# A twelve-sublayer decoder: quantised weights made inside an attention, feed-forward and cross-attention loops cut into tiles and quads

### What is the reference?

```python
# layer 1 feed-forward: top 4 of 16 experts (capacity 128), plus a shared gated network, inner width 352
# layer 2 attention: 16 query heads on 4 key heads of 128, window 32 and 4 sink tokens
# layer 2 cross-attention
scores = coef * (Q @ K.T)                       # K = V = ctx_2048
thr = top_k(scores, 54)[..., -1:]
att = softmax(where(scores < thr, -inf, scores))
out = (att @ V) @ W_o.T
# layer 2 feed-forward, inner = 704: every operand quantised to 8 bits by row
q = round(v / scale) * scale;  scale = max(abs(v), axis=-1) / 127
gate, up = split(q(x) @ q(w_gate_up).T);  out = q(silu(gate) * up) @ q(w_down).T
# layer 3 feed-forward, inner = 1024: weights ternary by row (scale = mean(abs(w))), activations 8 bits
out = bitlinear(gelu(bitlinear(x, w1)), w2)
```

### Which lines change?

The weights of both quantised feed-forward layers are made in the 4-key-head attention: after each of its tiles 1 to 12 VectorE does one of scaling, dividing, rounding, on weights loaded both by row and transposed into `ctx_tok`, which is reloaded after them. The feed-forward loops are unrolled, with products three tiles ahead, statistics inside the loop and the first 12 tiles normalised before the last ones are done; the output is stored by quads there. The cross-attention runs in five groups of tiles. In the expert layer one weight matrix is loaded a layer earlier, the order of its loads and of the shared network's pieces is changed, and a restoring load is left out.

```diff
 # expert layer, SyncE
             for n in range(4):
+                if n == 2:
+                    sp.wait_ge(fetched[RING - 1], 16)
                 sp.dma_start(wgu[:, e].rearrange("p e c h n -> p (e c h n)"), d["l1f_wgu"][n]).then_inc(w_loaded[n], 16)
-                sp.dma_start(wd0[:, e, :].rearrange("p e n -> p (e n)"), d["l1f_wd0"][n]).then_inc(w_loaded[n], 16)
...
 # 4-key-head attention, SyncE
+            for m, (wt, part, outs, n) in enumerate(matrices):
+                k = outs // 128
+                if m:
+                    sp.wait_ge(s["w_quantised"], m)
+                sp.dma_start(staged[:, 0:k * n], d[f"{wt.name}_w{part}"]).then_inc(s["wr_loaded"], 16)
+                sp.wait_ge(s["w_scaled"], m + 1)
+                sp.dma_start(wt.spread[part - 1].rearrange("a (p k) -> p a k", p=128), scales[:, :, 0:k]).then_inc(s["w_spread"], 16)
+                sp.dma_start(staged[:, 0:chunked(wt, part) * outs], d[f"{wt.name}_w{part}T"]).then_inc(s["wt_loaded"], 16)
+                sp.wait_ge(s["w_spread"], 16 * (m + 1))
+                sp.dma_start((wt.row1 if part == 1 else wt.row2)[:], wt.spread[part - 1][0:1, :].broadcast_to([128, outs])).then_inc(s["w_rows"], 16)
+                sp.dma_start(inverse[:, 0:outs], wt.spread[part - 1][1:2, :].broadcast_to([128, outs])).then_inc(s["w_rows"], 16)
...
 # 4-key-head attention, VectorE
-            tiles(v, step)
+            for i in range(B):
+                step(i, i == 0, i == B - 1)
+                if 1 <= i <= 3 * len(matrices):
+                    (weight_scales, weight_divided, weight_rounded)[(i - 1) % 3]((i - 1) // 3)
...
 # cross-attention
+    GROUPS = ((0, 4), (4, 8), (8, 12), (12, 14), (14, 16))
...
+            for n in range(len(GROUPS)):
+                select(n)
+                if n:
+                    stats(*GROUPS[n - 1])
+                if n == len(GROUPS) - 1:
+                    moments(0, EARLY)
+                    normalise(0, EARLY, 1)
+            stats(*GROUPS[-1])
+            moments(EARLY, B)
+            normalise(EARLY, B, 2)
...
 # quantised feed-forward, SyncE
+            if not g.turn_next:
+                for t0, t1 in ((0, 4), (4, 8), (8, 12), (12, 16)):
+                    sp.wait_ge(s["ln_out"], t1)
+                    sp.dma_start(g.out[t0:t1].rearrange("b s d -> s b d"), g.x[:, t0:t1, :]).then_inc(s["stored"], 16)
+                sp.wait_ge(s["stored"], 64)
...
 # quantised feed-forward, TensorE
+            for i in range(B):
+                t = i % 2
+                if i >= 2:
+                    pe.wait_ge(s["back_made"], i - 1)
+                pe.wait_ge(s["hq_done"], i + 1)
+                for k, n in enumerate(W2):
+                    mm = nc.tensor.transpose(bits[6 + t][0:n, k * 128:(k + 1) * 128], hq[t][:, k * 128:k * 128 + n], g.identb[:])
+                mm.then_inc(s["h_turned"], 1)
+                if i + 3 < B:
+                    up(i + 3)
+                pe.wait_ge(s["h_turned_out"], i + 1)
+                for k, n in enumerate(W2):
+                    mm = nc.tensor.matmul(down_bank[t], hqT[t][0:n, k, :], wt.q2T[0:n, k, :], start=k == 0, stop=k == C2 - 1)
+                mm.then_inc(s["down"], 1)
...
 # quantised feed-forward, VectorE
+            for q in range(QUADS):
+                quad(q)
             scale_up(0)
-            pairs(v, step)
-            v.wait_ge(s["added"], B + PAIR)
-            dve_norm(v, g, s["ln_stats"], s["ln_mean"], s["ln_sqrt"], s["ln_out"])
+            scale_up(1)
+            for i in range(B):
+                scale_inner(i)
+                if i + 2 < B:
+                    scale_up(i + 2)
+                if i >= 1:
+                    scale_down(i - 1)
+                if i >= 2:
+                    stats(i - 2)
+                if i == EARLY + 2:
+                    moments(0, EARLY)
+            invert(0, EARLY, 1)
+            normalise(0, GROUP)
+            scale_down(B - 1)
+            normalise(GROUP, EARLY)
+            stats(B - 2)
+            stats(B - 1)
+            moments(EARLY, B)
+            invert(EARLY, B, 2)
+            normalise(EARLY, B)
```

More of the change, by code:

```diff
@@ L2102, in _ @@
             for q in range(1, QUADS):
-                for k in range(3):
-                    shared_in(3 * q + k)
+                for n in range(max(3 * q, 4), 3 * q + 3):
+                    shared_in(n)
                 shared_out(q - 1)
@@ L2282, in stats @@
                     dve_stats(v, g, t, added, s["ln_stats"])
[L2284 to L2292, removed]
+            shared_mid(4)
+            shared_mid(5)
+            add_shared(0)
+            v.wait_ge(s["sh_done"], 2)
+            shared_mid(6)
+            add_routed(0)
+            shared_mid(7)
+            shared_mid(8)
+            add_shared(1)
+            v.wait_ge(s["sh_done"], 4)
+            shared_mid(9)
+            add_routed(1)
+            shared_mid(10)
             add_routed(2)
-            add_shared(2)
+            shared_mid(11)
             add_routed(3)
             stats(0, 8, (s["chain"], count[0]))
-            stats(8, 12, (s["sh_done"], 6))
+            add_shared(2)
+            stats(8, EARLY, (s["sh_done"], 6))
             moments(0, EARLY)
+            normalise(0, 8, 1)
             add_shared(3)
-            stats(12, 16, (s["sh_done"], 8))
+            stats(EARLY, B, (s["sh_done"], 8))
             moments(EARLY, B)
-            normalise(0, EARLY, 1)
+            normalise(8, EARLY, 1)
             normalise(EARLY, B, 2)
@@ L2335, in layer2_attention @@
         SHARE = HEADS // KV
+        staged = g.mem[:].rearrange("p b d -> p (b d)")
+        inverse = L.sb("inverse", [128, 1408])
+        scales = L.sb("scales", [128, 2, 11])
+        matrices = [(wt, part, (wt.up, D)[part - 1], (D, wt.inner)[part - 1]) for wt in g.quantised for part in (1, 2)]
         block = L.block()
@@ L2449, in step, with weight_scales @@
                     add(i - 1)
+            def weight_scales(m):
+                wt, part, outs, n = matrices[m]
+                k = outs // 128
+                scale, data = scales[:, 0, 0:k], staged[:, 0:k * n].rearrange("p (k n) -> p k n", n=n)
+                v.wait_ge(s["wr_loaded"], 16 * (m + 1))
+                if wt.ternary:
+                    V.tensor_reduce(scale, data, AX.X, ALU.add, apply_absolute_value=True).then_inc(s["w_summed"], 1)
+                    v.wait_ge(s["w_summed"], m + 1)
+                    V.tensor_scalar(scale, scale, 1.0 / n, 1e-5, ALU.mult, ALU.max).then_inc(s["w_floored"], 1)
+                else:
+                    V.tensor_reduce(scale, data, AX.X, ALU.max, apply_absolute_value=True).then_inc(s["w_summed"], 1)
+                    v.wait_ge(s["w_summed"], m + 1)
+                    V.tensor_scalar(scale, scale, 1.0 / 127.0, 1e-8, ALU.mult, ALU.max).then_inc(s["w_floored"], 1)
+                v.wait_ge(s["w_floored"], m + 1)
+                V.reciprocal(scales[:, 1, 0:k], scale).then_inc(s["w_scaled"], 1)
@@ new lines, in weight_divided, with weight_rounded @@
+            def weight_divided(m):
+                wt, part, outs, n = matrices[m]
+                data = staged[:, 0:chunked(wt, part) * outs].rearrange("p (c m) -> p c m", m=outs)
+                v.wait_ge(s["wt_loaded"], 16 * (m + 1))
+                v.wait_ge(s["w_rows"], 32 * (m + 1))
+                V.tensor_tensor(data, data, bc(inverse[:, 0:outs], 1, chunked(wt, part)), ALU.mult).then_inc(s["w_divided"], 1)
+            def weight_rounded(m):
+                wt, part, outs, n = matrices[m]
+                data = staged[:, 0:chunked(wt, part) * outs].rearrange("p (c m) -> p c m", m=outs)
+                into = wt.q1T if part == 1 else wt.q2T
+                v.wait_ge(s["w_divided"], m + 1)
+                if wt.ternary:
+                    V.tensor_scalar(data, data, ROUND, -ROUND, ALU.add, ALU.add).then_inc(s["w_rounded"], 1)
+                    v.wait_ge(s["w_rounded"], m - 1)
+                    V.tensor_scalar(into[:], data, -1.0, 1.0, ALU.max, ALU.min).then_inc(s["w_quantised"], 1)
+                else:
+                    V.tensor_scalar(into[:], data, ROUND, -ROUND, ALU.add, ALU.add).then_inc(s["w_quantised"], 1)
@@ L2585, in _ @@
[L2585 to L2593, removed]
@@ L2604, in _ @@
[L2604 to L2612, removed]
+            pe.wait_ge(s["wq_loaded"], 16)
@@ new lines, in _ @@
+            for q in range(QUADS):
+                for m in range(DC):
+                    n = q * DC + m
+                    if n >= 2:
+                        pe.wait_ge(s["q_out"], n - 1)
+                    for c in range(DC):
+                        mm = nc.tensor.matmul(ps[:, n % 2, :], wq[:, c, m * 128:(m + 1) * 128], g.xT[:, c, q * 512:(q + 1) * 512],
+                                              start=c == 0, stop=c == 1)
+                    mm.then_inc(s["queries"], 1)
+                pe.wait_ge(s["q_out"], DC * q + DC)
+                if q >= 2:
+                    pe.wait_ge(s["sc_out"], q - 1)
```

(210 more changed lines are left out.)

368 lines of the change are left out of this document (146 added, 222 removed).

### What did one profiled run look like?

The page is one execution under the profiler, slowest core; times in us unless marked ns, Lnnn a source line. Parts: engine busy times, 40 slices in busy tenths (PEclk is TensorE's granted clock), DMA queues, the critical chain, the costliest instruction groups (busy, mean ns, idle before and its releaser), DMA issues. The chain is left out here.

```text
span 2933.1 us, 45191 instructions
## 1 busy us (share of the span) xinstructions
PE 2248.4 (77%) x18630; PEld 1725.2 (59%) x18679; DVE 1900.4 (65%) x3121; ACT 1283.9 (44%) x1627; POOL 353.7 (12%) x161
## 2 busy tenths in 40 slices
PE   7975278999999999997138789999953457877643
PEld 4654146777777767777124579999933224554422
DVE  5765677778887788875882434334437785773676
ACT  4642155666666666664422133333321343443144
POOL 0000012222232222320115000000000011000000
PEclk9987689999999999998569899999986679997867
DMA  3000121122121221222125400000000000000000
GB/s 131 1 1 12 23 64 49 54 75 55 49 54 56 73 55 50 53 60 72 61 82 146 166 23 0 0 0 0 0 8 1 30 0 24 2 1 15 1 29 29
DMA packets 159610, 117.72 MB, mean 40 GB/s; under 512 B 116176, under 2 KB 146000, under 8 KB 153680
## 3 DMA queue, kind: packets, MB, share of 16 engines
q1 hardware_dynamic: 156368, 110.99, 12.3%
q0 software_dynamic: 3072, 4.33, 0.9%
HBM read 97.64 MB, written 17.64 MB: 39 GB/s over the span
## 5 line engine op out<-in xcount | busy, mean ns | idle before, releaser
L1447 DVE SCALAR_TENSOR_TENSOR ctx_chan<-l1a_raw,l1a_cw,ctx_chan 128x1024 f32<-128x1024 f32 x192 | 230.8, 1275 | 19.5 <-ACT ctx_chan L1298 18.5
L1060 PE MATMUL banks<-x_chan,l1a_wp 128*128 128x512 f32 x512 | 230.6, 604 | 5.0 <-DMA l1a_wp<-in_l1a_wp_dram 5.0
L1024 POOL TENSOR_TENSOR l1a_sq<-ctx_chan 128x1024 f32<-128x1024 f32 x16 | 152.3, 9517 | 356.7 <-ACT ctx_chan L1302 356.7
L1060 PEld LDWEIGHTS banks<-x_chan,l1a_wp 128*128 128x128 f32 x512 | 98.1, 194 | 116.9 <-issue 110.8
L2475 PE MATMUL banks<-x_chan,l2a_wq 128*128 (+1 forms) x1024 | 124.2, 282 | 9.5 <-ACT l2a_ready L2378 4.9
L2475 PEld LDWEIGHTS banks<-x_chan,l2a_wq 128*128 128x128 f32 x1024 | 122.6, 198 | 11.4 <-issue 5.6
L1097 PE MATMUL banks<-l1a_wo,l1a_oT 128*128 128x256 f32 x512 | 121.8, 387 | 0.0
L1045 POOL TENSOR_TENSOR l1a_al<-l1a_aT,l1a_outer 128x1024 f32<-128x1024 f32 x32 | 74.8, 2359 | 327.2 <-DVE l1a_aT L1507 327.2
L2496 PE MATMUL banks<-l2a_wo,l2a_oT 128*128 128x256 f32 x512 | 113.2, 379 | 1.2 <-ACT l2a_oT L2402 1.2
L96 PE MATMUL banks<-ident,x_tok 128*128 128x128 f32 x288 | 56.8, 360 | 74.5 <-DVE x_tok L134 58.5
L1068 PE MATMUL banks<-l1a_wz,x_chan 128*128 128x256 f32 x512 | 113.7, 380 | 0.0
(11 more groups left out here) (604 smaller groups left out, 5908.2 us busy)
## 6 DMA issues: line engine op xcount, KB each, us to landing
ctx_tok<-l1a_rows_mem SPq DMA_DIRECT2D x16, 1024.0 KB, 6.6
l1a_sq<-l1a_norm_mem SPq DMA_DIRECT2D x16, 1024.0 KB, 4.5
ctx_tok<-in_ctx_dram SPq DMA_DIRECT2D x3, 2048.0 KB, 12.4
ctx_chan<-in_ctxT_dram SPq DMA_DIRECT2D x3, 2048.0 KB, 15.8
l1f_wgu<-in_l1f_wgu_dram SPq DMA_DIRECT2D x4, 1408.0 KB, 10.7
moe_sums<-l1x_zero SPq DMA_DIRECT2D x2, 2176.0 KB, 11.0
l1a_wp<-in_l1a_wp_dram SPq DMA_DIRECT2D x8, 512.0 KB, 3.3
l1f_wgu<-moe_sums SPq DMA_DIRECT2D x8, 512.0 KB, 8.1
```

The lines of the kernel that those rows point to most:

```text
L1024: P.tensor_tensor(sq[:, 0, :], conv[:, 0, :], conv[:, 0, :], ALU.mult).then_inc(s["k_squared"], 1)
L1060: mm = MM(ps[:, 2 * (u % 2) + q, :], wp[:, c, u * 128:(u + 1) * 128], g.xT[:, c, t0:t0 + 512], start=c == 0, stop=c == 1)
L1447: V.scalar_tensor_tensor(t, raw[:, u, :, j:j + S], cw[:, c, j:j + 1], t, ALU.mult, ALU.add).then_inc(s["conv_done" if step == 2 else "conv ...
```

### What were the times without the change?

| what | value |
|---|---|
| median of three executions | 2930.05 us (2928.51 to 2932.92) |
| the profiled execution, its time / its span | 2934.89 us / 2933.1 us |
| PE, PEld, DVE, ACT busy | 77%, 59%, 65%, 44% of the span |
| mean granted TensorE clock | 0.882 |
| 704-wide layer, VectorE per tile: scaled product, gate, largest, scale, inverse, scaling, output | 1.68, 0.89, 0.89, 0.15, 0.16, 0.59, 0.48 us |
| 1024-wide layer, VectorE per tile: scaled product, largest, scale, inverse, scaling, output | 1.22, 1.22, 0.16, 0.17, 0.76, 0.49 us |
| statistics of one tile, normalising one tile | 0.43, 0.41 us (16 in a row: 5.3, 5.3 us) |
| largest eight of 16 tiles; replacing them in one tile | 3.19 us; 0.28 us |
| last normalising ends / span ends | 2923.92 / 2933.1 us |

### Faster or slower?

The edit saved 4.1% of the run time.

The changed kernel takes 2810.35 us (median of four executions, 2803.90 to 2811.68) against 2930.44 us before, a ratio of 0.9585 with a 95% interval from 0.9569 to 0.9602: 120 us less. The profiled execution took 2809.51 us, its span is 2807.2 us. The forecast was 2799 us, between 2775 and 2832.

What follows compares the result with a forecast made beforehand. VectorE was taken to set the end in three places: feed-forward preparation, feed-forward loops and cross-attention. Savings of 49 + 14 + 16 + 5 + 42 + 5 = 131 us lead from 2930 to 2799 us, between 2775 and 2832.

Steps and rivals of the forecast that it cites:

- Preparation in the feed-forward layers: Both feed-forward layers, before the first scaled product: ready weights leave four quads, 13 us; 24 and about 25 us saved.
- The attention has room for the weights: Attention: some 35 us of VectorE weight work costs nothing, as VectorE idles 162.4 us before the value copies alone.
- Loops, priced by VectorE's own work per tile: Feed-forward loops: 704-wide layer saves 10 us plus 4 from earlier turning, 1024-wide layer saves 16 us.
- the tile of the 704-wide layer: 704-wide feed-forward loop: VectorE's own work about 5.15 us per tile, statistics included, 82 us in all.
- the round trip over ScalarE and TensorE: 1024-wide feed-forward loop: raises a tile from 4.4 us of VectorE work to perhaps 4.7 us.
- Output stored in quads: End of the kernel: storing in quads shortens the final 9.2 us by 5 us.
- Cross-attention in groups: Cross-attention: selection starts some 14 us sooner, 7 us of passes leave VectorE, two tiles' work stays behind; 42 us saved.
- the cost of more chained steps: Cross-attention: a deduction for working in groups, already taken off within the 42 us saved; about 2 us.
- Expert layer: Expert layer: the change gives some 5 us.
- The way to a slower kernel: Attention: weight pieces land ahead of PE's needs, late loads hold VectorE; twelve at 15 us add 180, ending at 2980.

### Why was the prediction right, and where its steps missed?

The main cause of the 120 us: VectorE was the engine that everything waited for in three stages, and the change took work out of its way or gave the others work while it was busy. With the weights of the two feed-forward layers made in their own layers again, these took 34.3 us more and the attention was as long as before (466.3 us against 466.4); with the cross-attention phase by phase again, that stage took 35.5 us more (132.1 instead of 96.6); with the feed-forward loops in pairs again, the two layers took 31.2 us more. That is 101 of the 126 us between the two profiled spans. The rest is 10.9 us that remain of the two layers' 76.4, the expert layer (8.4) and 5.6 in stages that hardly changed. The 10.9 go to the input quantised by quads and the output stored by quads only by subtraction: no kernel without these was run. The 5.6 can't be given to the change: the stages ahead of the expert layer took between 1508.2 and 1522.8 us in six profiled executions of kernels that are nearly the same there.

Step by step, with what was forecast:

- Preparation in the feed-forward layers, 49 us saved, as with ready weights only four quads of input scaling, 13 us of VectorE, were to be left: measured 44.4 (22.4 and 22.0). To the first scaled product the saving was even 26.8 and 27.1 us, but VectorE then waited 4.5 us for ScalarE in the 704-wide layer and 5.2 us in the other. ScalarE rounds and copies four quads (a quad is four tiles) of the input, each with a turn, a transposition, on TensorE between, and loads a function table before it gets to the first activation; the forecast's 13 us held nothing for this wait.
- The attention has room for the weights, as VectorE idles there: right. VectorE's added work was 26.6 us, not 35, and the stage kept its length, 467.0 and 466.4 us, with TensorE busy in 448 of them. With the work inside, it took between 466.4 and 468.2 us in four profiled executions.
- Loops, priced by VectorE's own work per tile: 14 us in the 704-wide layer, measured 7.7; 16 in the 1024-wide one, measured 19.0. The step that failed is the tile of the 704-wide layer, priced at 5.15 us: it took 5.47, as its gate product takes 1.30 us instead of 0.89 when GpSimd's addition runs beside it. With the addition delayed until that product is done, the tiles took 5.0 us less and the period was 5.03. In the 1024-wide layer the round trip over ScalarE and TensorE, priced at 0.3 us per tile, cost nothing: 4.21 us a tile, with no wait of VectorE in it.
- Output stored in quads, 5 us: measured 5.3.
- Cross-attention in groups, 42 us, as the selection starts sooner and only two tiles' work stays behind it: measured 35.5. The start was undersized and the rest oversized. Up to the first selection 24.9 us were saved (40.5 to 15.6), 21 forecast. From there the forecast counted on another 21 and got 10.6: behind the selection 23.0 us went (36.0 to 13.0), but the selection itself grew from 55.6 to 68.0 us, by 12.4, where the forecast left about 2 for "the cost of more chained steps". That term was the mis-sized one. The rounds themselves took 7.0 us more (1.17 us a round for two tiles, 2.08 for four, 7.53 for sixteen); the statistics of 12 tiles (about 4 us) and 2.8 us of waiting for tiles to come back from ScalarE had no term at all.
- Expert layer, 5 us: measured 8.4, read from the traces only; which of its edits gave it stays open.

The six terms measured are 44.4 + 7.7 + 19.0 + 5.3 + 35.5 + 8.4 = 120.3 us against 131 forecast. Three terms were too high, by 17.4 us together, and three too low, by 6.7; that the sum came within 11 us is in part these errors cancelling, which is luck. The way to a slower kernel, late loads that hold VectorE ahead of what TensorE needs, did not come: no piece of the weights shows a wait of more than 0.1 us in the attention.

### What carries over to other kernels?

Look for the stage in which one engine is full and another is half idle, and put independent work of the idle engine's queue there, even work that belongs to a much later layer: 26.6 us of VectorE work cost at most 2 us under a full TensorE, and took 34 us out of two layers in which the others waited for it. Where one engine sets the pace, cut the phases into groups so that its first input comes early and its last output is small, but count what each group adds to the engine itself: rounds of two tiles cost 0.59 us per tile, of sixteen 0.47. In a kernel of twelve stages, judge a change of 1% by the stage it touches: executions of one and the same kernel lay up to 15.7 us apart, over half of such a change.

### What did the runs show of the hardware?

GpSimd and VectorE got in each other's way in two instructions that don't wait for one another. VectorE's product of two tiles in on-chip memory took 1.30 us when GpSimd's addition (0.73 us) had begun 0.17 us before it, and 0.87 us alone; a reduction beside the same addition was not slowed. Where the product began first, it was the addition that suffered, as in the third tile of the changed kernel:

```profile
2257.88 0.88 DVE L3034 TENSOR_TENSOR l2f_h<-l2f_h,l2f_gu 128x704 f32<-128x704 f32 x1
2258.05 1.29 POOL L2899 TENSOR_TENSOR x_tok<-x_tok,l2f_back 128x256 f32<-128x256 f32 x1 [27.93 <-DVE l2f_back L3051]
```

Here the product keeps its 0.88 us and the addition takes 1.29 instead of 0.73. The kernel before has both cases, an addition of 1.22 us begun 0.26 us behind a product, and products of 1.12 to 1.35 us begun behind an addition. The Trainium skill, page "SBUF — State Buffer", section "SBUF: two separate sides", has this as an exclusive lock: a VectorE operation with two inputs in that memory and a GpSimd operation that reads it share a port pair, and the later one waits for the whole of the earlier. By that rule the product would start only when the addition ends, 0.56 us late, and in the third tile the addition 0.71 us late; the trace agrees in kind and in who loses, and shows less in size, 0.43 and 0.56 us.

TensorE's granted clock was at its lower level all through the selection of the cross-attention when TensorE had nothing to do there, and mostly above it when it had products. Before (same columns as the stretches above):

```profile
2188.00:2236.50 48.50, 0.00 (x0) 0.00 (x0) 48.05 (x305) 1.91 (x1) 0.00 (x0) 0.50 0.00 0
```

and after:

```profile
2149.00:2217.90 68.90, 50.43 (x225) 38.44 (x224) 63.48 (x361) 25.59 (x61) 0.00 (x0) 0.88 0.00 1
```

0.50 is the lower of its two levels, 1.2 GHz; with products among the selection the mean was 0.88 (0.74 to 1.00 in stretches of 10 us). With the cross-attention of before put back in the changed kernel it was 0.50 again, over 48.5 us without a product. What the lower clock costs the phases behind the selection was not measured by itself.
